# Hybrid attention and expert kernel: one instruction order replaced by another, with expert products between the heads' products of the last two images

## The chip, the cores and the metric

One NeuronCore of a Trainium2 chip. The metric is the device time of one execution in microseconds (us); the kernel before took 107.23 us (median of 3 runs, 105.71 to 107.28).

## What is computed

The input is `x`, four images of 16 x 16 pixels with 64 channels: 1024 tokens of 64 numbers, all fp32. Three layers follow each other:

```python
q, k, v = xf @ wq + bq, xf @ wk + bk, xf @ wv + bv          # 8, 8, 64 columns
x = gamma * softmax(q @ k.T) @ v + x                        # per image, 256 x 256
t = tokens(x); s = layernorm(t)
qs = einsum('bti,hij->bhtj', s, Q)                          # 8 heads
Omega = einsum('bhtj,buj->bhtu', qs, s) * tril
t = t + einsum('bhtu,bhui->bti', Omega, einsum('hij,buj->bhui', E, s))
u = layernorm(t)
p = softmax(u @ gate_w + gate_b); keep the two largest of 16, scaled to sum 1
t = t + sum_e weight_e * ((silu(u @ w1[e]) * (u @ w2[e])) @ w3[e])   # hidden 128
```

## The kernel before, in words

The work is cut into named steps, each with a number. `SCHEDULE` (line 57) is one list of all 313 steps. Every engine walks this list from front to end and issues its own instructions of each step, so the list fixes the order on every engine: TensorE (PE), VectorE (DVE), ScalarE (ACT), GpSimd (POOL) and the queue of SyncE (SP). The engines meet only at semaphores. `BANKS` (line 108) gives, in the same order, the PSUM bank of each use up to the expert stage; a use waits until the one before in its bank has been emptied (`wait_free`, line 254).

The numbers 0 to 3 are images in the first two layers. Per image the steps are: "transpose x", "project qk", "project v", "score", "max" (DVE), "exp" (ACT), "transpose prob", "attend", "residual 1" and "normalise 1" (DVE, with "rstd 1" on POOL between them), then for the heads "transpose s", "gram" (line 770), "query" (L785), "causal" (L802), "mask" (DVE L598), "carry" (L815), "within" (L827), "copy y" (ACT L459), "sum" (L842: the sum over heads), "copy sum" (ACT L465), "untranspose sum" (L699), "residual 2", "rstd 2" and "normalise 2", and "transpose s2" and "stack s2" (ACT L409), which lay the normalised tokens out for the experts. "stack x" (ACT) and "stack x lo" (DVE L501) split the transposed input in two fp32r parts.

The expert stage works on halves of 512 tokens. Half 0 is images 0 and 1, half 1 is images 2 and 3. Per half: "gate" (PE L859), "logits" (DVE L617 to L621), "gate exp" (ACT L469), "gate top" (DVE L625 to L631), "gate weights" (DVE L633 to L641), "transpose weights" (PE L865), "copy weights" (ACT L472), and "spread weights" (SP): the 32 KB of weights go to a scratch in HBM (L313) and, once that landed, come back in five chunks, each broadcast to 128 partitions as `dbc` (L322; experts 0-1, 2-3, 4-7, 8-11, 12-15). The chunks of half 1 wait for the last user of that chunk in half 0.

There are 32 units, 16 experts of half 0 and then of half 1. Unit n takes: "up" n (PE L885, two products of the tokens, into a `u1` bank, 2 of them, and a `u2` bank, 3 of them); "silu" n (ACT L480, of `u1`); "times" n (DVE L649, `u2` times the silu); "weigh" n (POOL L391, times `dbc`, into `hid`). Every fourth unit (3, 7, 11, ...) has no weigh: DVE takes `u2` times `dbc` (L655) and then times the silu (L663). "down" k (PE L904) multiplies units 2k and 2k+1 by `w3`. Limits by buffers: "up" n waits until `u2` of unit n-3 and `u1` of unit n-2 are read; "times" n waits for `hid` of unit n-4 (its `uu` slot); "silu" n for the use of unit n-3's silu. The end is "output", "add half", "store half" for half 0, and "gather" (L926), "last experts" (L936), "add rest" and "store rest" for half 1.

Which steps stand where: before, all products of the heads up to "sum" 3 stand ahead of "up" 0; "gate" 1 stands behind "up" 5, and "transpose weights" 1 behind "up" 12. TensorE switches 26 times between a step whose products are on 64 x 64 tiles ("query", "causal", "within", "up", "down") and one of another shape.

Of the kernel before, what the change touches and what calls it, by code (L numbers as in the profile page):

```python
# [49 lines left out]
def on_dve(unit):  # L50
# [12 lines left out]
     ("qk lo", 2), ("transpose e", 0), ("score", 1), ("copy e", 0), ("max", 1), ("copy prob", 0), ("project v", 2),  # L63
     ("exp", 1), ("score", 2), ("attend", 0), ("stack x lo", 3), ("max", 2), ("project v", 3), ("residual 1", 0),
     ("copy v", 2), ("transpose prob", 1), ("project qk", 3), ("exp", 2), ("copy prob", 1), ("rstd 1", 0),
     ("transpose prob", 2), ("copy prob", 2), ("attend", 1), ("qk hi", 3), ("normalise 1", 0), ("attend", 2),
     ("transpose s", 0), ("stack s", 0), ("residual 1", 1), ("gram", 0), ("qk lo", 3), ("query", 0), ("rstd 1", 1),
     ("copy gram", 0), ("normalise 1", 1), ("score", 3), ("transpose s", 1), ("copy query", 0), ("stack s", 1),
     ("gram", 1), ("causal", 0), ("copy v", 3), ("copy gram", 1), ("max", 3), ("query", 1), ("carry", 0),
     ("residual 1", 2), ("mask", 0), ("exp", 3), ("copy query", 1), ("rstd 1", 2), ("transpose prob", 3),  # L70
     ("within", 0), ("causal", 1), ("normalise 1", 2), ("mask", 1), ("copy prob", 3), ("copy y", 0), ("attend", 3),
     ("carry", 1), ("residual 1", 3), ("transpose s", 2), ("stack s", 2), ("within", 1), ("query", 2), ("sum", 0),
     ("copy y", 1), ("rstd 1", 3), ("copy sum", 0), ("sum", 1), ("normalise 1", 3), ("copy query", 2),
     ("untranspose sum", 0), ("copy sum", 1), ("residual 2", 0), ("transpose s", 3), ("gram", 2),
     ("untranspose sum", 1), ("stack s", 3), ("gram", 3), ("copy gram", 2), ("residual 2", 1), ("rstd 2", 0),
     ("normalise 2", 0), ("query", 3), ("causal", 2), ("rstd 2", 1), ("transpose s2", 0), ("normalise 2", 1),
# [10 lines left out]
     ("silu", 7), ("down", 0), ("times", 6), ("gate exp", 1), ("up", 8), ("times", 7), ("gate top", 1), ("up", 9),  # L87
     ("weigh", 6), ("down", 1), ("silu", 8), ("down", 2), ("silu", 9), ("down", 3), ("up", 10), ("silu", 10),
     ("times", 8), ("times", 9), ("weigh", 8), ("up", 11), ("up", 12), ("gate weights", 1), ("weigh", 9),
     ("silu", 11), ("times", 10), ("transpose weights", 1), ("times", 11), ("weigh", 10), ("copy weights", 1),  # L90
     ("down", 4), ("up", 13), ("silu", 12), ("up", 14), ("times", 12), ("silu", 13), ("weigh", 12), ("up", 15),
# [877 lines left out]
```

## Time and profile before

| what | us |
|---|---|
| median of 3 runs | 107.23 (105.71 to 107.28) |
| profiled execution, its own time | 103.98 |
| its span in the trace | 102.2 |
| TensorE busy in the span | 92.7 |
| VectorE, ScalarE, GpSimd busy | 69.7, 52.2, 44.2 |

Engines in the profile: PE is the matmul part of TensorE, PEld its weight loads, SPq the queue of SyncE. L885 is line 885 of the kernel. "x16" is a count of instructions; one "up" or "down" is 8 of them (x8), since an fp32 product takes two. The end of a matmul is modelled, so the time of a step is best read from its start to the start of the next.

### The profile page before, as it was taken

To read this page: it belongs to the slowest core of one execution; us is meant where nothing else is said; L and a number is where in the kernel's file an instruction comes from. 1 tells how busy PE (TensorE), PEld (TensorE's weight loads), DVE (VectorE), ACT (ScalarE), POOL (GpSimd) and SP (SyncE) were. 2 spreads that over 40 slices of the span, in tenths; PEclk is the share of its full clock that TensorE was granted. 3 is DMA by queue.
4 is the path that set the end of the run, shared out by engine and by line. 5 is a ranking of instruction groups with operands and counts; after the bars stand their busy time and mean duration, and the time that the engine had idled before them with its cause. 6 is when DMAs were issued, how large, how long until landed. Compare 5 with 4: busy or idle time off the path is not lost.

```text
span 102.2 us, 2377 instructions
## 1 busy us (share of the span) xinstructions
PE 92.7 (91%) x848; PEld 53.6 (52%) x848; DVE 69.7 (68%) x210; ACT 52.2 (51%) x105; POOL 44.2 (43%) x57
## 2 busy tenths in 40 slices
PE   0258999999999999999989999999999999999990
PEld 0047988866776876775513533322444444333590
DVE  0345898998095176387396798999967985792831
ACT  5133978477534647144675459445544744442400
POOL 5875002102002022000052969675999299956400
PEclk9999999999999999999999999999999999999996
DMA  1279995000000000000069997000599960002002
GB/s 26 11 145 215 188 180 90 3 6 0 0 0 6 0 3 0 6 0 0 13 130 353 428 417 308 13 3 19 176 385 413 426 250 0 0 0 51 6 0 51
DMA packets 9501, 11.05 MB, mean 108 GB/s; under 512 B 6002, under 2 KB 8194, under 8 KB 8722
## 3 DMA queue, kind: packets, MB, share of 16 engines
q1 hardware_dynamic: 9394, 10.86, 34.7%
q0 software_dynamic: 96, 0.04, 0.7%
q8 instruction: 7, 0.11, 0.4%
q14 instruction: 4, 0.03, 0.1%
HBM read 10.57 MB, written 0.33 MB: 107 GB/s over the span
## 4 chain that ended last, share of the span: by engine, by line
PE 67%; DMA 10%; DVE 9%; issue 4%; SPq 3%; POOL 2%; ACT 2%; DVEq 0%; POOLq 0%
PE bank L885 15%; PE bank L904 8%; PE bank L815 6%; PE bank L699 5%; DMA dbc<-dispatch_scratch 4%; DMA x_in<-in_x 4%; PE bank L827 4%; PE bank L802 4%; PE bank L785 4%; PE bank L758 4%; DVE uu L649 4%; PE bank L842 3%; POOL hid L391 2%; DMA dispatch_scratch<-dispT 2%; PE bank L926 2%
## 5 line engine op out<-in xcount | busy, mean ns | idle before, releaser
L391 POOL TENSOR_TENSOR hid<-uu,dbc 128x512 f32<-128x512 f32 x24 | 31.9, 1354 | 11.1 <-DVE uu L649 7.7
L885 PE MATMUL bank<-s2T,w_in 64*64 64x512 f32 x256 | 31.5, 596 | 0.9 <-DVE uu L649 0.7
L480 ACT ACTIVATE sil<-bank 128x512 f32<-128x512 f32 x32 | 19.0, 597 | 19.3 <-PE bank L885 19.3
L381 POOL TENSOR_TENSOR rstd<-veps,neg_half 128x2 f32<-128x2 f32 x8 | 5.6, 702 | 38.5 <-DVE veps L511 38.5
L649 DVE TENSOR_TENSOR uu<-bank,sil 128x512 f32<-128x512 f32 x24 | 16.0, 685 | 4.3 <-ACT sil L480 4.0
L885 PEld LDWEIGHTS bank<-s2T,w_in 64*64 64x64 f32 x256 | 9.8, 132 | 16.7 <-issue 12.3
L904 PE MATMUL bank<-hid,w_in 64*64 64x512 f32 x120 | 15.4, 594 | 0.1
L904 PEld LDWEIGHTS bank<-hid,w_in 64*64 64x64 f32 x120 | 4.8, 132 | 7.9 <-issue 4.6
L663 DVE TENSOR_TENSOR hid<-uu,sil 128x512 f32<-128x512 f32 (+1 forms) x9 | 8.3, 926 | 0.3
L655 DVE TENSOR_TENSOR uu<-bank,dbc 128x512 f32<-128x512 f32 x8 | 5.5, 688 | 2.7 <-DMA dbc<-dispatch_scratch 1.6
L815 PE MATMUL bank<-qs,gram 128*128 128x256 f32 x24 | 6.1, 390 | 0.0
L699 PE MATMUL bank<-ident,x_in 128*64 128x128 f32 x8 | 2.3, 417 | 4.2 <-DMA x_in<-in_x 4.2
L459 ACT ACTIVATE y<-bank 128x512 f32<-128x512 f32 x8 | 4.3, 594 | 3.4 <-PE bank L827 3.4
L598 DVE TENSOR_TENSOR omega<-bank,tri 128x512 f32<-128x512 f32 x8 | 5.2, 687 | 1.3 <-PE bank L802 1.2
L433 ACT ACTIVATE hi_part<-bank,b_col,lo_rows 128x256 fp32r<-128x256 f32 x8 | 4.1, 564 | 2.5 <-PE bank L694 2.5
L520 DVE TENSOR_SCALAR sd<-x,mv,rstd 128x128 f32<-128x128 f32 x8 | 2.4, 343 | 3.9 <-PE bank L827 3.6
L452 ACT ACTIVATE qs<-bank 128x512 f32<-128x512 f32 x8 | 4.3, 596 | 1.1 <-PE bank L785 1.1
L815 PEld LDWEIGHTS bank<-qs,gram 128*128 128x128 f32 x24 | 4.2, 190 | 1.2 <-issue 0.8
L606 DVE TENSOR_TENSOR x<-x,bank 128x128 f32<-128x128 f32 x4 | 1.2, 288 | 4.8 <-PE bank L699 4.7
L827 PE MATMUL bank<-omega,sd 64*64 64x256 f32 x64 | 4.3, 386 | 0.0
L785 PE MATMUL bank<-sT,q_in 64*64 64x256 f32 x64 | 4.3, 382 | 0.0
L802 PE MATMUL bank<-qs,sT 64*64 64x256 f32 x64 | 4.3, 382 | 0.0
(121 smaller groups left out, 139.4 us busy)
## 6 DMA issues: line engine op xcount, KB each, us to landing
dbc<-dispatch_scratch SPq DMA_DIRECT2D x6, 1024.0 KB, 8.8
dbc<-dispatch_scratch SPq DMA_DIRECT2D x4, 512.0 KB, 4.7
w_in<-in_L_ffn_w SPq DMA_DIRECT2D x3, 512.0 KB, 7.6
x_in<-in_x SPq DMA_DIRECT2D x1, 192.0 KB, 4.0
q_in<-in_L_attn_Q SPq DMA_DIRECT2D x2, 64.0 KB, 3.5
e_in<-in_L_attn_E SPq DMA_DIRECT2D x1, 128.0 KB, 3.2
out<-x SPq DMA_DIRECT2D x1, 128.0 KB, 2.0
out<-x SPq DMA_DIRECT2D x2, 64.0 KB, 1.7
```

Source lines behind the costliest of these rows:

```text
L381: nc.gpsimd.tensor_tensor(rstd[:, norm, i, :], veps[:, norm, i, :], neg_half[:], ALU.pow).then_inc(rstd_ready[norm], 1)
L391: nc.gpsimd.tensor_tensor(hid[:, i % HID], uu[:, i % UU], dbc[:, e, :], ALU.mult).then_inc(hid_done, 1)
L480: nc.scalar.activation(sil[:, i % SIL], banks[U1_BANK[i % 2]][:], ACT.Silu).then_inc(sil_done, 1)
L649: nc.vector.tensor_tensor(uu[:, i % UU], banks[U2_BANK[i % 3]][:], sil[:, i % SIL], ALU.mult).then_inc(uu_done, 1)
L663: nc.vector.tensor_tensor(hid[:, i % HID, cols], uu[:, i % UU, cols], sil[:, i % SIL, cols], ALU.mult).then_inc(hid_by_dve, 1)
L699: last = nc.tensor.transpose(bank_of(use, b)[0:src.shape[-1], tile(k)], src, ident[:])
L785: last = nc.tensor.matmul(bank_of(f"Q{half}", i)[C * g:C * (g + 1), TOKENS * m:TOKENS * (m + 1)], q_in[rows, m, g, :], sT[rows, img(i)], s ...
L802: last = nc.tensor.matmul(bank_of(f"O{g}", i)[C * part:C * (part + 1), TOKENS * d:TOKENS * (d + 1)], sT[rows, chunk], qs[rows, i % DEPTH, ...
L815: nc.tensor.matmul(bank_of(f"Y{part}", i)[:, TOKENS * d:TOKENS * (d + 1)], gram[:, i % DEPTH, 2 * d + part - 1].rearrange("p g c -> p (g c)"),
L827: last = nc.tensor.matmul(bank_of(f"Y{part}", i)[C * g:C * (g + 1), TOKENS * d:TOKENS * (d + 1)], sd[rows, i % DEPTH, d, 0, :], omega[rows ...
L885: last = nc.tensor.matmul(banks[bank[i % len(bank)]][C * c:C * (c + 1), :], w_in[rows, HIDDEN * e + C * c:HIDDEN * e + C * (c + 1)], s2T[r ...
L904: last = nc.tensor.matmul(banks[Y_BANK[r]][C * n:C * (n + 1), :], w3_in[rows, e + n, :], hid[rows, (2 * i + n) % HID], start=(e == 0), sto ...
```

## The change

The steps are the same 313, each once; their order in `SCHEDULE` is another, and with it the 78 entries of `BANKS` (still 78). "max" i gets a wait for i >= 2. The diff, cut to the parts from which the steps below are read:

```diff
 SCHEDULE = (
     [("split wqk", 0), ("transpose x", 0), ("stack x", 0), ("bias row", 0), ("bias", 0), ("stack x lo", 0),
...
-     ("max", 0), ("project qk", 1), ("stack x lo", 2), ("copy v", 0), ("project v", 1), ("stack x", 3),
-     ("project qk", 2), ("exp", 0), ("copy v", 1), ("qk hi", 1), ("qk hi", 2), ("qk lo", 1), ("transpose prob", 0),
...
-     ("gate", 0), ("mask", 2), ("causal", 3), ("logits", 0), ("mask", 3), ("gate exp", 0), ("within", 2),
-     ("gate top", 0), ("copy y", 2), ("gate weights", 0), ("carry", 3), ("within", 3), ("sum", 2),
-     ("transpose weights", 0), ("copy y", 3), ("sum", 3), ("copy weights", 0), ("spread weights", 0),
-     ("copy sum", 2), ("untranspose sum", 2), ("residual 2", 2), ("copy sum", 3), ("up", 0), ("silu", 0),
-     ("untranspose sum", 3), ("rstd 2", 2), ("residual 2", 3), ("rstd 2", 3), ("normalise 2", 2), ("up", 1),
-     ("times", 0), ("up", 2), ("normalise 2", 3), ("silu", 1), ("up", 3), ("transpose s2", 2), ("transpose s2", 3),
-     ("times", 1), ("weigh", 0), ("silu", 2), ("silu", 3), ("times", 2), ("stack s2", 2), ("weigh", 1),
-     ("times", 3), ("up", 4), ("stack s2", 3), ("silu", 4), ("up", 5), ("silu", 5), ("gate", 1), ("times", 4),
-     ("up", 6), ("up", 7), ("silu", 6), ("weigh", 2), ("weigh", 4), ("times", 5), ("logits", 1), ("weigh", 5),
...
+     ("qk lo", 0), ("score", 0), ("stack x lo", 1), ("stack x", 2), ("transpose x", 3), ("max", 0), ("stack x", 3),
+     ("project v", 0), ("project qk", 1), ("stack x lo", 2), ("stack x lo", 3), ("project v", 1), ("copy v", 0),
+     ("copy v", 1), ("project qk", 2), ("exp", 0), ("transpose prob", 0), ("qk hi", 1), ("qk hi", 2),
...
+     ("stack s2", 1), ("causal", 2), ("copy query", 3), ("copy gram", 3), ("gate", 0), ("logits", 0),
+     ("gate exp", 0), ("mask", 2), ("gate top", 0), ("causal", 3), ("up", 0), ("gate weights", 0), ("carry", 2),
+     ("within", 2), ("silu", 0), ("up", 1), ("copy y", 2), ("transpose weights", 0), ("copy weights", 0),
+     ("sum", 2), ("silu", 1), ("spread weights", 0), ("mask", 3), ("times", 0), ("carry", 3), ("copy sum", 2),
+     ("untranspose sum", 2), ("times", 1), ("within", 3), ("copy y", 3), ("residual 2", 2), ("up", 2),
+     ("rstd 2", 2), ("silu", 2), ("normalise 2", 2), ("up", 3), ("sum", 3), ("copy sum", 3), ("times", 2),
+     ("weigh", 0), ("transpose s2", 2), ("weigh", 1), ("untranspose sum", 3), ("silu", 3), ("up", 4),
+     ("stack s2", 2), ("up", 5), ("silu", 4), ("residual 2", 3), ("silu", 5), ("rstd 2", 3), ("times", 3),
+     ("times", 4), ("up", 6), ("down", 0), ("normalise 2", 3), ("weigh", 2), ("weigh", 4), ("times", 5), ("up", 7),
+     ("transpose s2", 3), ("silu", 6), ("up", 8), ("silu", 7), ("stack s2", 3), ("silu", 8), ("gate", 1),
+     ("times", 6), ("up", 9), ("weigh", 5), ("times", 7), ("down", 1), ("logits", 1), ("times", 8), ("silu", 9),
+     ("times", 9), ("weigh", 6), ("weigh", 8), ("up", 10), ("gate exp", 1), ("silu", 10), ("gate top", 1),
+     ("times", 10), ("up", 11), ("down", 2), ("weigh", 9), ("up", 12), ("gate weights", 1), ("silu", 11),
+     ("silu", 12), ("down", 3), ("up", 13), ("weigh", 10), ("down", 4), ("times", 11), ("silu", 13), ("times", 12),
+     ("transpose weights", 1), ("up", 14), ("times", 13), ("copy weights", 1), ("down", 5), ("silu", 14),
+     ("up", 15), ("silu", 15), ("up", 16), ("weigh", 12), ("times", 14), ("silu", 16), ("up", 17), ("times", 15),
+     ("weigh", 13), ("weigh", 14), ("spread weights", 1), ("silu", 17), ("times", 16), ("up", 18), ("times", 17),
+     ("up", 19), ("silu", 18), ("weigh", 16), ("up", 20), ("down", 6), ("silu", 19), ("times", 18), ("silu", 20),
...
                 if name == "max":
+                    if i >= 2:
+                        wait_emptied(dve, "S", i - 2)
                     wait_filled(dve, "S", i)
```

What stands in the parts left out, in TensorE's order. In the heads of images 0 and 1, before: "gram" 1, "causal" 0, "query" 1, "carry" 0, "transpose prob" 3, "within" 0, "causal" 1, "attend" 3, "carry" 1, "transpose s" 2, "within" 1, "query" 2, "sum" 0, "sum" 1. After: "gram" 1, "query" 1, "causal" 0, "transpose prob" 3, "carry" 0, "causal" 1, "within" 0, "carry" 1, "attend" 3, "within" 1, "transpose s" 2, "sum" 0, "sum" 1. Behind "up" 13, before: "up" 14, 15, 16, "down" 5, "up" 17, 18, "down" 6, "up" 19, 20, "down" 7, then two ups and a down in turn. After: "transpose weights" 1, "up" 14, "down" 5, "up" 15 to 20, "down" 6, "up" 21, "down" 7, "up" 22, 23, "output", "up" 24, 25, "down" 8, "up" 26, "down" 9, "up" 27, 28, "down" 10, "up" 29, 30, "down" 11 to 14, "up" 31. With the new order TensorE switches 28 times between 64 x 64 tiles and another shape.

## Rows read from the trace of the kernel before

**Rows 1.** Page of the profile, part 1: busy time of each engine in the span

```profile
PE 92.7 (91%) x848; PEld 53.6 (52%) x848; DVE 69.7 (68%) x210; ACT 52.2 (51%) x105; POOL 44.2 (43%) x57
```

**Rows 2.** Busy time by stretch: us, then each engine's busy time and (x) instructions

```profile
48.00:60.00 12.00, 11.26 (x105) 4.72 (x99) 8.16 (x25) 7.33 (x15) 5.60 (x5) 1.00 0.67 239
60.00:73.00 13.00, 12.78 (x117) 4.24 (x113) 12.22 (x34) 7.65 (x13) 9.18 (x7) 1.00 0.31 125
73.00:96.00 23.00, 23.00 (x213) 9.02 (x205) 17.27 (x27) 10.87 (x20) 18.23 (x15) 1.00 0.47 181
```

**Rows 3.** Chain that ended last, in order of time: start, us, what

```profile
23.14 1.02 PE bank L802 x16
...
39.28 0.86 PE bank L802 x16
...
73.83 0.86 PE bank L904 x8
```

**Rows 4.** Timeline of TensorE from 48 to 74 us: start, us, line, operation

```profile
48.38 0.30 PE L865 MATMUL bank<-ident,disp 128*64 128x128 f32 x1
...
51.27 1.95 PE L885 MATMUL bank<-s2T,w_in 64*64 64x512 f32 x16
53.78 1.09 PE L885 MATMUL bank<-s2T,w_in 64*64 64x512 f32 x8 [0.57 <-DVE uu L649]
...
57.27 1.06 PE L859 MATMUL bank<-gate_in,s2T 64*128 64x16 f32 x8
58.26 2.33 PE L885 MATMUL bank<-s2T,w_in 64*64 64x512 f32 x16
60.37 1.07 PE L904 MATMUL bank<-hid,w_in 64*64 64x512 f32 x8
...
62.95 3.15 PE L904 MATMUL bank<-hid,w_in 64*64 64x512 f32 x24
65.92 2.81 PE L885 MATMUL bank<-s2T,w_in 64*64 64x512 f32 x24
68.68 0.30 PE L865 MATMUL bank<-ident,disp 128*64 128x128 f32 x1
...
69.82 1.90 PE L885 MATMUL bank<-s2T,w_in 64*64 64x512 f32 x16
71.88 1.95 PE L885 MATMUL bank<-s2T,w_in 64*64 64x512 f32 x16 [0.17 <-DVE uu L649]
```

**Rows 5.** Timeline of ScalarE at the first silu

```profile
50.13 1.28 ACT L480 ACT_TABLE_LOAD   x1
```

**Rows 6.** Timeline of VectorE: parts of both gates, a weighing on DVE

```profile
47.68 0.23 DVE L640 TENSOR_TENSOR dsel<-probs,rest 128x64 f32<-128x64 f32 x1
...
59.87 0.21 DVE L617 TENSOR_TENSOR lg<-bank,gate_b_in 128x64 f32<-128x64 f32 x1
...
62.80 0.22 DVE L625 TENSOR_REDUCE gsum<-gp 128x4 f32<-128x64 f32 x1 [0.22 <-ACT gp L469]
...
67.15 1.22 DVE L640 TENSOR_TENSOR dsel<-probs,rest 128x64 f32<-128x64 f32 x1
...
68.40 0.22 DVE L641 TENSOR_TENSOR disp<-dsel,trec 128x64 f32<-128x64 f32 x1
...
69.86 1.28 DVE L663 TENSOR_TENSOR hid<-uu,sil 128x512 f32<-128x512 f32 x1
```

**Rows 7.** Timeline of VectorE and GpSimd: where the broadcast weights are waited for, and "weigh" 16

```profile
56.90 0.69 DVE L655 TENSOR_TENSOR uu<-bank,dbc 128x512 f32<-128x512 f32 x1 [1.55 <-DMA dbc<-dispatch_scratch]
...
60.75 2.97 POOL L391 TENSOR_TENSOR hid<-uu,dbc 128x512 f32<-128x512 f32 x2 [0.86 <-DMA dbc<-dispatch_scratch]
...
75.97 1.27 POOL L391 TENSOR_TENSOR hid<-uu,dbc 128x512 f32<-128x512 f32 x1
```

**Rows 8.** First stage: DVE's steps ahead of "score" 1, and "score" 1 itself

```profile
12.13 1.65 DVE L560 SCALAR_TENSOR_TENSOR qk<-bank,b_col,hi_part 128x256 fp32r<-128x256 f32 x4
...
13.09 0.47 PE L746 MATMUL bank<-qk 128*128 128x256 f32 x2
...
14.41 0.42 DVE L501 TENSOR_TENSOR xT<-bank,xT 64x256 fp32r<-64x256 f32 x1
```

More of the change, by code:

```diff
@@ L58 @@
     [("split wqk", 0), ("transpose x", 0), ("stack x", 0), ("bias row", 0), ("bias", 0), ("stack x lo", 0),
[4 rows of a table removed]
[L63 to L76, printed above, removed]
@@ L87 @@
[L87 to L91, printed above, removed]
@@ L92 @@
-     ("times", 13), ("silu", 14), ("times", 14), ("up", 16), ("down", 5), ("silu", 15), ("weigh", 13), ("silu", 16),
-     ("weigh", 14), ("up", 17), ("silu", 17), ("times", 15), ("spread weights", 1), ("up", 18), ("silu", 18),
-     ("down", 6), ("times", 16), ("up", 19), ("times", 17), ("silu", 19), ("times", 18), ("up", 20), ("weigh", 16),
-     ("times", 19), ("down", 7), ("silu", 20), ("up", 21), ("weigh", 17), ("copy half", 0), ("up", 22),
-     ("silu", 21), ("join half", 0), ("times", 20), ("weigh", 18), ("times", 21), ("silu", 22), ("down", 8),
@@ L102 @@
-     ("times", 30), ("weigh", 29), ("weigh", 30), ("down", 13), ("down", 14), ("up", 31), ("copy rest", 0),
-     ("join rest", 0), ("gather", 0), ("store half", 0), ("silu", 31), ("times", 31), ("last experts", 0),
-     ("last experts", 1), ("add rest", 0), ("store rest", 0)])
[5 rows of a table added]
+     ("score", 2), ("attend", 0), ("copy e", 0), ("project qk", 3), ("max", 2), ("exp", 1), ("residual 1", 0),
+     ("transpose prob", 1), ("project v", 3), ("exp", 2), ("transpose prob", 2), ("copy prob", 1), ("attend", 1),
@@ new lines @@
+     ("copy v", 2), ("copy prob", 2), ("attend", 2), ("rstd 1", 0), ("normalise 1", 0), ("transpose s", 0),
+     ("qk hi", 3), ("residual 1", 1), ("qk lo", 3), ("rstd 1", 1), ("gram", 0), ("stack s", 0), ("normalise 1", 1),
+     ("query", 0), ("score", 3), ("copy gram", 0), ("transpose s", 1), ("gram", 1), ("stack s", 1), ("max", 3),
+     ("copy query", 0), ("residual 1", 2), ("query", 1), ("causal", 0), ("exp", 3), ("transpose prob", 3),
+     ("copy v", 3), ("carry", 0), ("mask", 0), ("copy query", 1), ("causal", 1), ("copy gram", 1), ("rstd 1", 2),
@@ new lines @@
+     ("within", 0), ("mask", 1), ("normalise 1", 2), ("carry", 1), ("copy prob", 3), ("attend", 3), ("copy y", 0),
+     ("residual 1", 3), ("rstd 1", 3), ("within", 1), ("transpose s", 2), ("copy y", 1), ("sum", 0),
+     ("copy sum", 0), ("sum", 1), ("normalise 1", 3), ("stack s", 2), ("copy sum", 1), ("untranspose sum", 0),
+     ("transpose s", 3), ("residual 2", 0), ("gram", 2), ("rstd 2", 0), ("untranspose sum", 1), ("residual 2", 1),
+     ("query", 2), ("stack s", 3), ("normalise 2", 0), ("copy gram", 2), ("copy query", 2), ("rstd 2", 1),
@@ new lines @@
+     ("join half", 0), ("silu", 22), ("weigh", 17), ("weigh", 18), ("times", 21), ("output", 0), ("silu", 23),
+     ("weigh", 20), ("up", 24), ("silu", 24), ("times", 22), ("up", 25), ("silu", 25), ("weigh", 21), ("down", 8),
+     ("times", 23), ("times", 24), ("up", 26), ("add half", 0), ("times", 25), ("down", 9), ("weigh", 22),
+     ("silu", 26), ("weigh", 24), ("up", 27), ("times", 26), ("silu", 27), ("up", 28), ("silu", 28), ("down", 10),
+     ("times", 27), ("up", 29), ("weigh", 25), ("weigh", 26), ("silu", 29), ("up", 30), ("down", 11), ("down", 12),
@@ L107 @@
+     ("times", 28), ("down", 13), ("store half", 0), ("times", 29), ("weigh", 28), ("silu", 30), ("weigh", 29),
+     ("times", 30), ("down", 14), ("weigh", 30), ("up", 31), ("join rest", 0), ("copy rest", 0), ("silu", 31),
+     ("gather", 0), ("times", 31), ("last experts", 0), ("last experts", 1), ("add rest", 0), ("store rest", 0)])
 U1_BANK, U2_BANK, Y_BANK, OUT_BANK = (0, 1), (2, 3, 4), (5, 6), (7, 0)
 BANKS = (
-    0, 1, 2, 3, 4, 5, 6, 7, 0, 1, 2, 3, 4, 5, 6, 0, 3, 1, 2, 4, 0, 5, 6, 7, 3, 4, 2, 5, 1, 3, 4, 5, 6, 7, 1, 3,
@@ L110 @@
[L110 to L111 removed]
+    0, 1, 2, 3, 4, 5, 6, 7, 0, 1, 2, 3, 4, 5, 7, 6, 0, 3, 1, 2, 4, 7, 5, 6, 0, 2, 1, 5, 3, 0, 2, 5, 4, 7, 3, 4,
+    0, 1, 2, 5, 6, 3, 0, 4, 1, 7, 2, 3, 0, 5, 6, 7, 4, 1, 3, 2, 0, 5, 6, 4, 7, 1, 3, 6, 4, 5, 7, 5, 7, 6, 5, 7,
+    7, 6, 5, 7, 7, 7)
 USES = {"bias": ["bias"], "transpose x": ["xT"], "project qk": ["q", "k"], "transpose e": ["eT"], "project v": ["v"],
```

10 lines of the change are left out of this document (2 added, 8 removed), and 4 rows, old and new, of the table SCHEDULE.

## The prediction

> **What bounds the kernel now.** I read the busy shares first, then the busy time by stretch, then TensorE's timeline against the chain that ended last. In the page TensorE is busy 92.7 us of 102.2, and no other engine passes 70 [rows 1]. From 73 to 96 us it is busy all 23 us; from 48 to 73 it misses under a us, and there VectorE is nearly full too, 12.22 of 13 us between 60 and 73 [rows 2]. So the kernel is bound by TensorE, and a new order of the same steps can only give back time in which TensorE issues nothing, or cost more of it.
>
> How much is that? Ends of matmuls are modelled, so I take starts. With nothing in the way an "up" or a "down" takes 0.86 us (8 instructions in the chain, which goes from start to start) [rows 3]. Two ups from 51.27 would end at 52.99 and the next starts at 53.78: 0.79 lost. From 58.26 to 60.37, two ups with a change of shape ahead: 2.11 for 1.88, 0.23 lost. Three downs from 62.95 to 65.92: 2.97 for 2.58, 0.39. Three ups from there to 68.68: 2.76 for 2.58, 0.18. Two from 69.82 to 71.88: 2.06 for 1.72, 0.34 [rows 4]. Together 1.9 us, all between 51 and 72. That is the most that this reorder can take from the expert stage; 2% of the profiled 103.98 is 2.1 us.
>
> **What the change moves.** The instruction sets are the same on each engine, so the sum is: switches of shape, holes closed, holes opened.
>
> *Switches of shape.* "causal" takes 1.02 us behind a product of another shape and 0.86 behind "query", which has its own shape [rows 3]: 0.16 per change. 28 changes instead of 26 give +0.3. Bounds: 0, if they fall where TensorE waits anyway, and 2 x 0.37 = +0.7, when the whole rest of a matmul is exposed (8 matmuls of an up last 1.09 in the timeline against 0.86 from start to start, 0.23, and the 0.16 of the change on top). I take 0.3, since both switches added stand in the head stage, where TensorE has no holes.
> The Trainium skill ("TensorEngine Tiling (Array Packing)", Key Properties) says that a change of the tiling mode drains TensorE. It gives no price; by it the term is anywhere up to the full drain, so +0.7 instead of +0.3, and 1.02 against 0.86 here shows a partial one.
>
> *First stage.* "stack x lo" 3, a DVE instruction of 0.42 us that ran at 14.41, now stands ahead of "copy v" 0, hence ahead of "qk lo" 1. "qk lo" 1 and 2 ran from 12.13, and "score" 1 followed at 13.09, right after the first two of the four [rows 8]. I take it that DVE had 0.1 to spare ahead of them, so "score" 1 comes 0.3 later: +0.3. Below, 0, if the max and exp behind it, now relieved of the same 0.42, catch up before "transpose prob" 2; above 0.42. The new wait of "max" 2 is for "exp" 0, finished some us before: 0; behind it on DVE stand residuals, and only for "max" 3 ("exp" 1) could it bite, also long done. In the head stage "sum" 1 follows "within" 1 with only "transpose s" 2 and "sum" 0 between, while "copy y" 1 takes two ACT instructions: +0.1, bounds 0 and 0.4.
>
> *The hole of 0.79.* Before, ACT loads a table for the silu at 50.13 for 1.28 us, just when "up" 0 to 2 fill their banks [rows 5], and silu, times and so "up" 3 come late. Now "silu" 0 follows "gate exp" 0 with causal, carry and within products of images 2 and 3 for TensorE to do. The load is hidden: -0.8. What is late next is "copy y" 2, in ACT's queue behind that load and "silu" 0, and "sum" 2, "copy weights" 0 and the SP queue's store behind it. By my count the load ends about 45, "within" 2 about 46.9, so the queue is free in time; "sum" 2 follows its copies at once: +0.2 (bounds 0 and 0.8, should the load start late).
>
> *First weights.* "gate" 0 stands one "carry" earlier, and the mask of image 3 is behind the weights, but two ups, the two added switches and the 0.4 of above lie ahead of "transpose weights" 0: I get it at 47.8 against 48.38 [rows 4]. The chunks land 0.5 us earlier than before: for "times" 3 at 56.4 instead of 56.9, for "weigh" 4 at 60.2 instead of 60.75 [rows 7]. "up" 6 needs "times" 3, and DVE has "residual 2" 3 just before: +0.2, bounds 0 and 0.6.
>
> *Second weights.* This is where the order pays for its ups. "gate" 1 moves from behind 6 ups to behind 9 and one down, and "transpose s2" 3 waits for "normalise 2" 3, which now stands behind "times" 4. By my count "gate" 1 ends at 62.1 (before it began at 57.27 [rows 4], with its logits only at 59.87 [rows 6], held up by two multiplications on DVE). Then "logits" 0.7, "times" 8 and 9 1.3, with the table load and exp of ACT beside them, and "gate top", "times" 10 and "gate weights" 5.2 (before, 62.80 to 68.62 with two multiplications between [rows 6], less one of 0.69): 69.3, and with ACT's load, which can begin only behind "silu" 9, some 0.9 later. "transpose weights" 1 comes at about 70.2 against 68.68. Behind it stand "up" 14, which needs "times" 11, and "down" 5, which needs `hid` of unit 11, a DVE weighing of up to 1.28 us behind "gate weights" 1 [rows 6]. TensorE, arriving at 70.0, waits 0.2 for the weights, 0.3 at "up" 14, 0.4 at "down" 5. Six ups in a row follow, 0.86 us each, where DVE needs four of 0.69 [rows 7] and one of about 1.2 (1.28 at 69.86 [rows 6]) for four units, 0.99 each: another 0.3 at "up" 19. Holes opened: 1.2; the four of the old order in this stretch (0.23, 0.39, 0.18, 0.34) go: -1.1. Net +0.1, bounds -1.1 (TensorE never waits) and +2.5 (rival two).
>
> *The rest.* From 73 us on TensorE had no hole; with ups ahead of downs units are ready earlier, and the tail behind "up" 31 is the same: 0. "output" and "store half" come earlier and are not on the path.
>
> Sum: 0.3 + 0.3 + 0.1 - 0.8 + 0.2 + 0.2 + 0.1 = +0.4, and my walk through the second weights came out 0.2 to 0.7 above this balance, so I take +0.6: 104.6 us against the profiled execution's 103.98. Scaled to the median (107.23 / 103.98 = 1.031), 107.9 us. The profiled execution is 1.7 to 3.2% below the three runs, more than the change is worth; I scale, since nothing shows where those runs lost it.
>
> **Rivals.** *One, the holes close.* If DVE gets its lead (units 0 to 2 multiplied before the weights land, 0.5 us earlier), TensorE never waits behind 51 us: -1.9 + 0.3 for the switches = -1.6: 102.4, scaled 105.6, 1.5% faster. For it: TensorE has spare head products just where ACT's load sat. Against it: DVE's 12.22 us in 13 [rows 2] are the same instructions in the new order, and two normalisations of image 3 were moved into that stretch. To pass 2% it needs the first stage too.
>
> *Two, slower: the second weights come late.* Place: "gate top" and "gate weights" 1 on DVE, with POOL weighing beside them. `dsel` took 0.23 us at the first gate and 1.22 at the second [rows 6], with nothing else different than POOL's weighs. Four instructions of that chain read two SBUF tensors as it does; if each lost 1 us (two did not, before) the chain grows by some 2.3. Then "transpose weights" 1 is at 72.5, "up" 14 and "down" 5 wait 2.3 more, and the chunk for "times" 19, which came 8.5 us behind the transposition in the first half (48.38 to 56.90) [rows 4, 7], lands at 81, when "times" 19 is due at 79. It decides from a transposition later than 70.8, since 70.8 + 8.5 = 79.3. Sum 0.6 + 2.3 = +2.9: 106.9, scaled 110.2, 2.8% slower. For it: "weigh" 16 ran at 75.97 [rows 7], with little between landing and use even before. Against it: POOL is idle for 3.8 of the 13 us, and "down" 6 stands far behind.
> The Trainium skill ("SBUF — State Buffer", on the shared port pair) says that a DVE instruction with two SBUF inputs contends with a GpSimd instruction that reads SBUF and that the loser is blocked for the whole instruction. By this rule, the trace agrees: 1.22 is 0.23 and most of one weigh.
>
> *Three, the change doesn't do what it says:* the early ups have to wait for banks ("up" 0 for "copy query" 3) or just trade places, and nothing else moves: +0.3 for the switches, 104.3, scaled 107.5.
>
> **How the numbers follow.** Forecast (+0.6, with its own range of -0.8 to +2.0 us) 0.52; rival one 0.18; rival two 0.16; rival three 0.14. Faster than 2% needs rival one and more, a third of it and a little of the rest: 0.08. Slower than 2% is most of rival two and a little of the forecast's upper end: 0.17. Within 2%, about what a measurement of this kernel can tell from no change: 0.75. Range: from rival one's 105.6, less 0.3 for the spread of runs, to 109.9, which leaves out rival two's upper half: 105.3 to 109.9.
>
> **What would show it.** Right: no table load within 2 us ahead of "up" 2; the wait of "up" on `uu` at 53.8 gone; "transpose weights" 0 before 48.4 and "transpose weights" 1 behind 69.5; holes at "up" 14 and "down" 5; "causal" at 1.02 twice more often; from 78 us on TensorE without a hole. Wrong: TensorE dense from 50 us on (rival one), or `dsel` and its like at over 1 us several times with a hole of 2 us near 72 (rival two), or a hole in the head stage that I costed at 0.1.

## The result, and where the time went

The changed kernel took 105.75 us at the median of 20 runs (104.86 to 106.56), the kernel before 105.22 in 20 runs (103.65 to 109.54). The ratio is 1.0137, with an interval of 1.0107 to 1.0167: slower by 1.4%, a loss clear of the noise and less than 2%. The ratios of this document compare fast runs alone, since executions of both kernels now and then fall into a slower state, and so they are not the ratios of the medians. Run later again beside other kernels, the changed one came to 1.0111 (1.0038 to 1.0184). The profiled execution took 105.73, its span is 103.9.

The busy line of the profile's page, to be read against [rows 1], and the busy time by stretch, against [rows 2] (us; PE, PEld, DVE, ACT, POOL with their instructions; granted clock, DMA share, GB/s):

```profile
PE 93.5 (90%) x848; PEld 53.3 (51%) x848; DVE 68.8 (66%) x210; ACT 51.9 (50%) x105; POOL 44.2 (42%) x57
```

```profile
48.00:60.00 12.00, 11.06 (x110) 5.87 (x114) 8.37 (x24) 5.30 (x12) 5.60 (x6) 1.00 0.74 272
60.00:73.00 13.00, 12.27 (x107) 4.40 (x103) 11.32 (x35) 7.44 (x12) 8.12 (x7) 1.00 0.18 76
73.00:96.00 23.00, 22.75 (x212) 8.22 (x208) 16.67 (x26) 10.81 (x19) 18.88 (x15) 1.00 0.51 191
```

TensorE has the same 848 matmuls and loses time in the same two stretches, only more of it: it is busy for 11.06 us instead of 11.26 and for 12.27 instead of 12.78, and it loses a quarter of a us behind 73. Its timeline says where (start, us, line, operation; in brackets the idle time before and what ended it). Lines of the matmuls are one higher than before: L886 is "up", L905 "down", L866 "transpose weights", L828 "within", L860 "gate", L937 "last experts".

```profile
31.41 1.09 PE L828 MATMUL bank<-omega,sd 64*64 64x256 f32 x16
...
41.26 1.06 PE L860 MATMUL bank<-gate_in,s2T 64*128 64x16 f32 x8
...
47.56 0.27 PE L866 MATMUL bank<-ident,disp 128*64 128x128 f32 x1
48.05 1.09 PE L843 MATMUL bank<-y,e 128*64 128x128 f32 x16 [0.22 <-ACT y L458]
...
51.59 1.90 PE L886 MATMUL bank<-s2T,w_in 64*64 64x512 f32 x16
...
55.15 1.95 PE L886 MATMUL bank<-s2T,w_in 64*64 64x512 f32 x16
57.98 1.09 PE L886 MATMUL bank<-s2T,w_in 64*64 64x512 f32 x8 [0.88 <-DVE uu L656]
...
66.58 1.04 PE L905 MATMUL bank<-hid,w_in 64*64 64x512 f32 x8
68.34 1.09 PE L886 MATMUL bank<-s2T,w_in 64*64 64x512 f32 x8 [0.73 <-ACT sil L479]
...
71.94 0.30 PE L866 MATMUL bank<-ident,disp 128*64 128x128 f32 x1
72.17 1.09 PE L886 MATMUL bank<-s2T,w_in 64*64 64x512 f32 x8
...
73.93 3.67 PE L886 MATMUL bank<-s2T,w_in 64*64 64x512 f32 x32
77.85 1.95 PE L886 MATMUL bank<-s2T,w_in 64*64 64x512 f32 x16 [0.25 <-DVE uu L650]
...
99.48 1.95 PE L937 MATMUL bank<-w_in,hid 128*128 128x64 f32 x16
```

The same of the kernel before, beside [rows 4]: "transpose s" 2, "carry" 2, "gate" 0, ups 4 and 5, "last experts".

```profile
31.07 0.38 PE L699 MATMUL bank<-ident,sd 128*128 128x128 f32 x2
...
40.57 1.46 PE L815 MATMUL bank<-qs,gram 128*128 128x256 f32 x6
41.96 1.06 PE L859 MATMUL bank<-gate_in,s2T 64*128 64x16 f32 x8
...
55.39 1.95 PE L885 MATMUL bank<-s2T,w_in 64*64 64x512 f32 x16
...
97.80 1.95 PE L936 MATMUL bank<-w_in,hid 128*128 128x64 f32 x16
```

Ups 0 to 3 now run among the heads' products (the first at 43.17), and the hole of 0.79 at "up" 3 is gone. Four others have come, worked out from starts as before. "sum" 2 starts 0.49 behind "transpose weights" 0, where the other transposition of weights takes 0.23 to its successor (71.94 to 72.17): 0.26. Ups 4 and 5 take 2.83 to the next, where the same two took 1.88 before (55.39 to 57.27): 0.95 at "up" 6. "down" 2 takes 1.76 for 0.86: 0.90 at "up" 12. Ups 15 to 18 take 3.92 for 3.44: 0.48 at "up" 19. The sum is 2.6 against 1.9 before, 0.66 more.

The whole account needs one common point. In both lists "transpose s" 2 and "within" 1 stand next to each other, with the same products ahead of this pair. From the first of the two to "last experts" the kernel before took 97.80 - 31.07 = 66.73 us and the changed one 99.48 - 31.41 = 68.07, which is 1.34 more, or 1.3% of the span:

- 0.35 ahead of "gate" 0: 41.26 - 31.41 = 9.85 against 9.50, which is 41.96 - 31.07 less the 1.39 of "carry" 2; that one stood ahead of "gate" 0 and is behind it now. The two added changes of shape stand here, at the pair and behind it.
- 0.66 behind "gate" 0 in the holes.
- 0.33 behind "gate" 0 between steps without a hole: 99.48 - 41.26 = 58.22 against 97.80 - 41.96 + 1.39 = 57.23 is 0.99 more, holes included. Both lists have 16 changes of shape there, so it isn't their number. "transpose s2" 2 and 3, which stood together (54.80 to 55.39, 0.59), now stand apart and take 0.82 (54.44 to 54.89 and 60.71 to 61.08); the other 0.1 I can't assign.

From "score" 1 to the pair the changed kernel took 0.37 less (13.80 to 31.41 against 13.09 to 31.07), and "score" 1 itself came 0.71 later: 1.34 - 0.37 + 0.71 = 1.68, the distance between the two "last experts". The order alone doesn't make the 0.71: the same kernel executed again had "score" 1 at 12.85. It comes from a pace of TensorE in the first stage that changes at another time in each execution (last section).

What ended the two large holes stands in the other engines' timelines: VectorE ahead of "up" 6, ScalarE ahead of "up" 12.

```profile
54.70 2.51 POOL L390 TENSOR_TENSOR hid<-uu,dbc 128x512 f32<-128x512 f32 x2 [1.99 <-DMA dbc<-dispatch_scratch]
```

```profile
56.24 0.99 DVE L510 TENSOR_SCALAR veps<-mv 128x2 f32<-128x2 f32 x1
57.15 0.68 DVE L656 TENSOR_TENSOR uu<-bank,dbc 128x512 f32<-128x512 f32 x1
```

```profile
43.41 1.28 ACT L479 ACT_TABLE_LOAD   x1
...
64.83 1.28 ACT L468 ACT_TABLE_LOAD   x1
...
66.40 1.28 ACT L479 ACT_TABLE_LOAD   x1
67.69 1.08 ACT L479 ACTIVATE sil<-bank 128x512 f32<-128x512 f32 x2
```

`veps`, two numbers per partition, takes 0.17 us elsewhere and 0.99 here, beside the second of GpSimd's two weighings from 54.70, and both end at 57.2. "times" 3 is right behind it, and "up" 6 needs that. At the second gate ScalarE is 2.85 us in two table loads and an exp between them (64.83 to 67.68); "silu" 10 stands behind them, "up" 12 needs it, and behind "up" 10 TensorE has only "up" 11 and one "down" to do meanwhile. Before, three downs stood in one row there [rows 4].

### The profile page after: what moved, and what is told of

Same layout as the page of the kernel before. It is cut to its first block, busy times and chain, and to the rows that moved or that the text cites. A ratio compares the mean times of both kernels' runs of the same rounds, so it can differ in the third digit from the quotient of the medians.

```text
span 103.9 us, 2379 instructions
## 1 busy us (share of the span) xinstructions
PE 93.5 (90%) x848; PEld 53.3 (51%) x848; DVE 68.8 (66%) x210; ACT 51.9 (50%) x105; POOL 44.2 (42%) x57
## 4 chain that ended last, share of the span: by engine, by line
PE 81%; DMA 4%; ACT 3%; DVE 3%; issue 3%; SPq 3%; ACTq 0%
PE bank L886 23%; PE bank L905 11%; PE bank L700 7%; PE bank L816 6%; PE bank L843 4%; PE bank L828 4%; PE bank L803 4%; PE bank L786 4%; DMA x_in<-in_x 4%; PE bank L759 3%; PE bank L860 2%; PE bank L927 2%; PE bank L937 2%; PE bank L772 2%; PE bank L747 2%
## 5 line engine op out<-in xcount | busy, mean ns | idle before, releaser
L886 PE MATMUL bank<-s2T,w_in 64*64 64x512 f32 x256 | 31.8, 596 | 1.9 <-DVE uu L656 0.9
L886 PEld LDWEIGHTS bank<-s2T,w_in 64*64 64x64 f32 x256 | 9.1, 132 | 17.0 <-issue 9.8
L905 PE MATMUL bank<-hid,w_in 64*64 64x512 f32 x120 | 15.1, 589 | 0.0
L905 PEld LDWEIGHTS bank<-hid,w_in 64*64 64x64 f32 x120 | 4.8, 133 | 8.1 <-issue 7.2
L664 DVE TENSOR_TENSOR hid<-uu,sil 128x512 f32<-128x512 f32 (+1 forms) x9 | 7.1, 800 | 0.3
L843 PE MATMUL bank<-y,e 128*64 128x128 f32 x64 | 4.2, 278 | 0.2 <-ACT y L458 0.2
L828 PE MATMUL bank<-omega,sd 64*64 64x256 f32 x64 | 4.3, 386 | 0.0
L559 DVE SCALAR_TENSOR_TENSOR qk<-bank,b_col,hi_part 128x256 fp32r<-128x256 f32 x8 | 3.4, 476 | 1.3 <-ACT hi_part L432 1.3
L843 PEld LDWEIGHTS bank<-y,e 128*64 128x64 f32 x64 | 3.5, 136 | 1.4 <-issue 1.4
```

The lines of the kernel that those rows point to most:

```text
L664: nc.vector.tensor_tensor(hid[:, i % HID, cols], uu[:, i % UU, cols], sil[:, i % SIL, cols], ALU.mult).then_inc(hid_by_dve, 1)
L828: last = nc.tensor.matmul(bank_of(f"Y{part}", i)[C * g:C * (g + 1), TOKENS * d:TOKENS * (d + 1)], sd[rows, i % DEPTH, d, 0, :], omega[rows ...
L843: last = nc.tensor.matmul(bank_of("RT", i)[C * d:C * (d + 1), 0:P], e2[:, m, :], y[:, i % DEPTH, :, d, m, :], start=(m == 0), stop=(m == P ...
L886: last = nc.tensor.matmul(banks[bank[i % len(bank)]][C * c:C * (c + 1), :], w_in[rows, HIDDEN * e + C * c:HIDDEN * e + C * (c + 1)], s2T[r ...
L905: last = nc.tensor.matmul(banks[Y_BANK[r]][C * n:C * (n + 1), :], w3_in[rows, e + n, :], hid[rows, (2 * i + n) % HID], start=(e == 0), sto ...
```

## Experiments

The theories: **A**, the loss is in the new order of the expert stage and the last two images, not in the first stage and the heads of images 0 and 1. **A1**, the hole at "up" 12 is missing cover for ScalarE's two table loads. **C**, the hole at "up" 6 is VectorE's `veps` shut out by a GpSimd weighing. The rivals: **B**, the loss is in the head order; **D**, "times" 3 waits for its weights; **F**, "residual 2" 3 stands too early. Others are told with the run that they belong to. For the old hole at "up" 3 there are two: **L**, ScalarE's table load made it, and **M**, VectorE's order did. The two lists hold the same steps up to the 92nd, in another order, so heads and rests can be joined; in every kernel below the entries of `BANKS` go with the new order, and every one has the added wait of "max". The joint is just ahead of the pair of the account, so both added changes of shape are in the rest. Beside the ratios the text gives the time from the pair to "last experts" in the run's trace, to be read against 66.73 before and 68.07 after.

**Old head, new rest.** The first 92 steps of before, the others of after.

```diff
- SCHEDULE = after[:92] + after[92:]
+ SCHEDULE = before[:92] + after[92:]
```

> Order of before up to "residual 1" 3 (the first 92 steps, banks renamed so that the last users agree), order of after from there on. Theory A (the time is lost in the expert stage: 0.95 us at "up" 6 and 0.90 us at "up" 12 in the trace of after, against holes of 1.9 us in all before): little changes, ratio to before 1.009 to 1.012, both holes still there. Rival B (the time is lost in the first stage and the heads of images 0 and 1, where after is 0.5 us behind at "sum" 0): ratio 1.004 to 1.007.

**New head, old rest.**

```diff
- SCHEDULE = before[:92] + before[92:]
+ SCHEDULE = after[:92] + before[92:]
```

> The opposite: order of after for the first 92 steps, order of before from there on. Theory A: ratio 1.002 to 1.005, the holes of before at 53.8 to 71.9. Rival B: 1.008 to 1.011. Together with the other half the two ratios should add up to about 1.4%, if nothing couples the parts.

With the old head 1.0202 (1.0128 to 1.0277), with the new head 1.0012 (0.9972 to 1.0052). From the pair on they took 68.64 and 66.81. The loss is in the rest, B falls; the first ratio is above what A expected (1.009 to 1.012), and the interval of the second leaves the head at most 0.5%. The old head with the new rest shows all the holes of after and two more by their rows, 0.28 at "transpose s2" 3 and 0.25 at "up" 8. The new head with the old rest has the hole of before at "up" 3, 0.58 by its row, and one of 0.72 at "transpose weights" 1, with less lost at the products ahead of it. Its "score" 1 started at 13.67, that of the changed kernel executed again at 12.85, with the same order of the head.

**The same kernel again**, the changed one, as a control beside the following ones:

> The changed kernel itself, as a measure of the others on the same chip: ratio to before 1.011 to 1.017. The holes at "up" 6 and "up" 12 are there again; the step from 0.21 to 0.12 us per 256 columns in the first stage may stand at another step, since it stood at three different times in five traces.

1.0111. Its trace has the same holes: 0.49 at "up" 6 (0.88 in the profiled execution), 0.73 at "up" 12, 0.25 at "up" 19, by their rows. From the pair on it took 67.68, 0.39 less than the profiled execution of the same kernel. That is the scale by which single traces are to be read here.

**A down more ahead of "up" 12.** Was the hole ScalarE's two loads with too little beside them?

```diff
- ("down", 2), ("weigh", 9), ("up", 12), ("gate weights", 1), ("silu", 11), ("silu", 12), ("down", 3), ("up", 13),
+ ("down", 2), ("weigh", 9), ("down", 3), ("up", 12), ("gate weights", 1), ("silu", 11), ("silu", 12), ("up", 13),
```

> The order of after with one step moved on TensorE: "down" 3 stands ahead of "up" 12. Theory A1 ("up" 12 waits for "silu" 10, which stands behind two table loads of ACT, and only one down covers them): "down" 3 fills the hole of 0.90 us, "up" 12 starts where it did and everything behind it up to "transpose weights" 1 stands 0.8 us earlier; the time falls by 0.4 to 0.8 us, ratio 1.006 to 1.010. Rival A2 (VectorE's gate chain sets "transpose weights" 1 and all behind it, as forecast): the hole moves behind it, ratio within 0.2% of 1.0137.

```profile
61.50 1.09 PE L886 MATMUL bank<-s2T,w_in 64*64 64x512 f32 x8 [0.25 <-DVE uu L650]
...
67.00 1.90 PE L905 MATMUL bank<-hid,w_in 64*64 64x512 f32 x16
68.76 2.00 PE L886 MATMUL bank<-s2T,w_in 64*64 64x512 f32 x16
```

1.0038 (0.9977 to 1.0098). The two downs take 1.76 together, and "up" 12 follows them without a wait of note. From "up" 8 to "last experts" the trace has 98.91 - 61.50 = 37.41 us against 99.48 - 61.08 = 38.40 in after: 0.99 less, the hole and a little. So A1 holds for what made the hole. That the kernel became faster isn't shown. The intervals of this run and of the control overlap, and from the pair on this execution took 67.96 against 68.07 and 67.68, because it had lost more ahead of "up" 8, where the order is the same: 1.00 at "up" 6 and 0.38 at "transpose s2" 3, by their rows.

**The other way round: the cover taken from the kernel before.** Its three downs in a row are spread among ups.

```diff
- ("down", 1), ("silu", 8), ("down", 2), ("silu", 9), ("down", 3), ("up", 10), ... ("up", 11), ("up", 12),
+ ("down", 1), ("silu", 8), ("silu", 9), ("up", 10), ... ("down", 2), ("up", 11), ("down", 3), ("up", 12),
```

> The order of before with "down" 2 and "down" 3 moved behind "up" 10 and "up" 11, so that only one down covers ACT's two table loads around "gate exp" 1, as in the changed kernel. Theory A1 (the cover is what "up" 12 of the changed kernel lacks): a hole of 0.8 to 1.6 us at "up" 10, which waits for "silu" 8; later holes shrink in part; ratio 1.003 to 1.010. Rival A2 (VectorE's gate chain sets the end of this stretch): "transpose weights" 1 and everything behind it stand where they did, ratio 0.998 to 1.002.

```profile
63.58 1.07 PE L905 MATMUL bank<-hid,w_in 64*64 64x512 f32 x8
65.36 1.09 PE L886 MATMUL bank<-s2T,w_in 64*64 64x512 f32 x8 [0.72 <-ACT sil L479]
```

ScalarE has its two loads at 61.85 and 63.42 and "silu" 8 at 64.71, for which "up" 10 waits; the hole appears where there had been 0.39: 1.78 for 0.86, 0.92. A1 is confirmed in both kernels. The time: 1.0042 (1.0002 to 1.0082), 0.4 us. From "down" 1 to "last experts" the trace is 0.38 longer (98.81 - 63.58 = 35.23 against 97.80 - 62.95 = 34.85), so of the 0.53 added by the hole 0.15 came back in smaller holes behind it. Ahead of "down" 1 this execution lost 0.87 at "up" 7, where the order is that of before; from the pair on it took 67.84.

**`veps` freed from the weighing.** In the changed kernel, "weigh" 1 goes behind "rstd 2" 3 in GpSimd's queue.

```diff
- ("weigh", 0), ("transpose s2", 2), ("weigh", 1), ... ("rstd 2", 3), ("times", 3),
+ ("weigh", 0), ("transpose s2", 2), ... ("rstd 2", 3), ("weigh", 1), ("times", 3),
```

> The order of after with one step moved on GpSimd: "weigh" 1 stands behind "rstd 2" 3, so no weigh runs beside the last instruction of "residual 2" 3 on VectorE (0.99 us there against 0.17 elsewhere), which stands ahead of "times" 3. Theory C (that instruction was blocked by the weigh, and this made "up" 6 late): it takes 0.17 us, "times" 3 starts at about 56.4 instead of 57.15, "up" 6 0.75 us earlier; "down" 0, whose product of unit 1 comes later, waits up to 0.5 us: time 0 to 0.4 us less. Rival D ("times" 3 waits for its broadcast weights): the instruction is short, but "times" 3 starts at 57.1 as before; time the same or 0.4 us more.

```profile
56.01 0.17 DVE L510 TENSOR_SCALAR veps<-mv 128x2 f32<-128x2 f32 x1
56.09 0.69 DVE L656 TENSOR_TENSOR uu<-bank,dbc 128x512 f32<-128x512 f32 x1
...
58.02 1.92 DVE L519 TENSOR_SCALAR s<-x,mv,rstd 128x128 f32<-128x128 f32 x2
```

```profile
54.91 3.10 PE L886 MATMUL bank<-s2T,w_in 64*64 64x512 f32 x24
58.78 1.09 PE L905 MATMUL bank<-hid,w_in 64*64 64x512 f32 x8 [0.76 <-POOL hid L390]
```

C holds: `veps` is back at 0.17, "times" 3 starts at 56.09 without waiting for a DMA (D falls), and "up" 6 follows "up" 5 at once. The traces with "weigh" 1 in its old place say the same. In the changed kernel, the control, the old head and the down moved, `veps` took 0.99, 0.59, 0.89 and 1.11 us, ended each time within 0.03 us of the end of the second weighing, and the hole at "up" 6 was 0.95, 0.55, 0.86 and 1.06.

And the edit brought nothing: 1.0153 (1.0096 to 1.0209), and 68.25 from the pair on. "down" 0 now waits for "weigh" 1, the 0.76 in the next row, so that from "up" 4 to "down" 0 it is 3.87 us against 3.71 in the changed kernel. The two `s` of "normalise 2" 3 take 1.92 beside the weighings, against 0.96 in the changed kernel; but they took 1.93 and 2.03 with the old head and with the down moved too, so this isn't the edit's doing alone. GpSimd is the third party of this stretch, where `veps`, `s` and `hid` all depend on when its weighings run.

**"residual 2" 3 behind "times" 4**, with the down moved as above.

```diff
- ("up", 5), ("silu", 4), ("residual 2", 3), ("silu", 5), ("rstd 2", 3), ("times", 3), ("times", 4), ("up", 6),
+ ("up", 5), ("silu", 4), ("silu", 5), ("times", 3), ("times", 4), ("residual 2", 3), ("weigh", 1), ("rstd 2", 3),
```

"weigh" 1 moves in the list too, but GpSimd's own order stays: both weighings ahead of "rstd 2" 3. One entry of `BANKS` is 7 instead of 5.

> As the kernel with "down" 3 ahead of "up" 12 (ratio 1.004), and "residual 2" 3 with its "rstd" stands behind "times" 4 instead of ahead of "times" 3. Theory F (what costs at "up" 6 is VectorE's order): "up" 6 starts 0.9 us earlier, and "transpose s2" 3 waits for its normalised tokens instead, a hole of 1 us or more at about 60; ratio 1.003 to 1.010. Rival G (that hole was free to close): no hole over 0.4 us before 66, ratio 0.994 to 0.999.

```profile
62.43 0.44 PE L700 MATMUL bank<-ident,s 128*128 128x128 f32 x2 [2.79 <-DVE s L519]
```

```profile
59.00:63.00 4.00, 1.08 (x10) 0.20 (x2) 3.20 (x5) 0.69 (x2) 3.13 (x3) 1.00 0.79 332
63.00:68.00 5.00, 4.88 (x28) 2.46 (x32) 3.13 (x7) 1.27 (x3) 3.84 (x3) 0.66 0.01 5
68.00:74.00 6.00, 6.00 (x44) 1.85 (x40) 3.96 (x22) 4.23 (x6) 2.93 (x3) 0.72 0.00 1
```

1.0538 (1.0452 to 1.0623), the largest loss of the study. Ups 4 to 6 are dense (24 matmuls from 54.97), as F had it, and the hole comes back threefold at "transpose s2" 3; the expected ratio was 1.003 to 1.010. Then the clock: TensorE was busy 1.08 of the 4 us to 63, and the granted clock behind it was 0.66 and 0.72, a mixture of its two levels (1.2 and 2.4 GHz). By the missing shares that is an estimated 5 x 0.34 + 6 x 0.28 = 3.4 us. Between the same starts, "gate" 1 and "up" 15, the trace gives 3.0: 14.19 (64.14 to 78.33) against 11.19 with the down moved alone (62.52 to 73.71), of the 4.8 by which "last experts" is later (103.70 against 98.91).

**Early ups in the kernel before.** Only the idea of the change in the old order: "up" 0 ahead of "sum" 3, "up" 1 behind it, their silus with them, and "times" 0 ahead of "residual 2" 2.

```diff
- ("sum", 3), ("copy weights", 0), ... ("copy sum", 3), ("up", 0), ("silu", 0), ... ("up", 1), ("times", 0),
+ ("up", 0), ("copy weights", 0), ("silu", 0), ("sum", 3), ... ("up", 1), ... ("times", 0), ("residual 2", 2),
```

> The idea of the change alone, put into the order of before: "up" 0 and "silu" 0 stand ahead of "sum" 3, "up" 1 ahead of "untranspose sum" 2, "times" 0 ahead of "residual 2" 2 (banks of the last sums changed so that the ups find theirs free). All else is the order of before. Theory A (the two early ups are good, since ACT's table load is covered; what costs is where the second gate stands afterwards): the hole of 0.79 us at "up" 3 is gone, the holes behind 60 us are those of before; ratio 0.992 to 0.998. Rival E (products ahead of the last sums cost as such, since the sums and so the second gate come later and VectorE is full): holes of over 1 us between 60 and 72 us, ratio 1.003 to 1.012.

```profile
54.71 0.44 PE L700 MATMUL bank<-ident,s 128*128 128x128 f32 x2 [0.84 <-DVE s L519]
55.64 0.44 PE L700 MATMUL bank<-ident,s 128*128 128x128 f32 x2 [0.49 <-DVE s L519]
56.33 3.64 PE L886 MATMUL bank<-s2T,w_in 64*64 64x512 f32 x16 [0.25 <-DVE uu L650]
59.90 1.06 PE L860 MATMUL bank<-gate_in,s2T 64*128 64x16 f32 x8
```

1.0118 (1.006 to 1.0176). The hole at "up" 3 is gone, and the normalised tokens of images 2 and 3, which had been ready in time, are waited for twice. In this execution the clock then fell (0.54 from 56.3 to 60): two ups took 3.57 from start to start instead of 1.88. "gate" 1 stands at 59.90 instead of 57.27, and the clock has 1.7 of that. E holds in that ups ahead of the last sums push these back, and with them the residuals, the normalisations and the second gate. Its holes of over 1 us between 60 and 72 did not come, and a part of the loss is the clock's: of the runs that enter the ratio, four had a mean granted clock of 1.00 and took 104.78 to 105.11, three had 0.98 and took 105.96 to 106.23.

**What made the old hole at "up" 3?** My prediction had put it on ScalarE's table load at 50.13 (theory L). Against it: "silu" 0 was done at 52.02, but VectorE took it up only at 52.95, behind the first normalisation (theory M). Three kernels, all in the order of before: the table loaded early by a silu of one column that nobody reads; "times" 0 ahead of "normalise 2" 2; and both.

```diff
 nc.scalar.activation(gp[:], lg[:], ACT.Exp).then_inc(gexp_done, 1)
+if i == 0:
+    nc.scalar.activation(warm[:], b_col[:, 0:1], ACT.Silu)
```

> The order of before with one instruction more on ScalarE: a silu of one column per partition behind "gate exp" 0, whose result nobody reads, so that the table for the silu is loaded near 44 us and not at 50.13. Theory L (the prediction's: the load makes silu, times and "up" 3 late): "up" 3 starts 0.5 to 0.8 earlier than at 53.78 and the time falls by 0.3 to 0.8 us, ratio 0.992 to 0.997. Theory M (VectorE's order: "times" 0 stands behind "normalise 2" 2 and started at 52.95, when silu 0 had been done at 52.02 for 0.9 us): "silu" 0 starts near 51.1 instead of 51.42, "times" 0 stays at 52.95, "up" 3 stays within 0.2 of 53.78, ratio 0.998 to 1.002.

```diff
- ("normalise 2", 2), ("up", 1), ("times", 0), ("up", 2), ("normalise 2", 3),
+ ("times", 0), ("normalise 2", 2), ("up", 1), ("up", 2), ("normalise 2", 3),
```

> The order of before with "times" 0 ahead of "normalise 2" 2 on VectorE, nothing else. Theory M (VectorE's order makes the hole at "up" 3): "times" 0 starts at 52.5 and "up" 3 at 53.3, 0.4 to 0.5 earlier; "transpose s2" 2 needs the normalisation at about 53.8 and still follows "up" 3 without a wait; time down by 0.1 to 0.5 us, ratio 0.995 to 0.999. Theory L (the table load makes it): "up" 3 within 0.2 of 53.78, ratio 0.998 to 1.002.

> Both edits of the two runs before: the silu's table loaded behind "gate exp" 0, and "times" 0 ahead of "normalise 2" 2. Theory M: as with "times" 0 moved alone, "up" 3 at 53.3, the early table gives nothing on top, ratio 0.995 to 0.999. If each is half of the cause: "up" 3 at 53.0 (two ups without a hole), the hole of 0.79 gone and the time down by 0.5 to 0.8 us, ratio 0.992 to 0.995. A version that beats both kernels would be this one. Theory L: as with the early table alone.

The early table (its timelines of ScalarE and TensorE; L889 is "up" there, and everything in this execution stands some 3.2 us later from the heads on, as the last section tells, so that only distances are read):

```profile
47.29 1.28 ACT L471 ACT_TABLE_LOAD   x1
...
54.29 0.60 ACT L482 ACTIVATE sil<-bank 128x512 f32<-128x512 f32 x1 [1.00 <-PE bank L889]
```

```profile
53.17 1.09 PE L889 MATMUL bank<-s2T,w_in 64*64 64x512 f32 x8
...
56.97 1.09 PE L889 MATMUL bank<-s2T,w_in 64*64 64x512 f32 x8 [0.57 <-DVE uu L653]
```

"times" 0 first (TensorE; L886 is "up"):

```profile
50.26 1.09 PE L886 MATMUL bank<-s2T,w_in 64*64 64x512 f32 x8
...
54.57 0.66 PE L700 MATMUL bank<-ident,s 128*128 128x128 f32 x4
```

With the table loaded 7 us ahead of it, "silu" 0 waits for its product, and still "up" 3 starts 3.80 behind "up" 0; before it was 3.79. The load cost "up" 3 nothing. With "times" 0 first ups 1 to 3 are dense (24 matmuls from 51.54), "up" 0 to "transpose s2" 2 takes 4.31 us instead of 4.81, and the early table adds nothing to that (50.66 to 54.97, 4.31 again). Theory M holds, L falls. From "up" 0 to "last experts" the trace is 0.41 shorter (47.40 against 47.81), no more than two traces of one kernel differ. The times don't show it: 1.001 (0.9944 to 1.0075) for the early table and 1.004 (0.9995 to 1.0084) for both; for "times" 0 alone no ratio came out, its six runs lay between 103.84 and 108.66 beside 103.31 to 109.07 of the kernel before. No version of the study beats the kernel before by anything that these runs can measure.

## Why the forecast held, and where its steps failed

The forecast was +0.6 us on the profiled execution, no change by 2% and slightly slower; measured +1.4%, within its range and at more than twice its centre. Its frame held: the instruction sets are equal, so the result is a balance of TensorE's holes and changes of shape.

- **Switches of shape, +0.3: held**, in size and in place. Both stand ahead of "gate" 0, and there the changed kernel lost 0.35. (The upper bound of 2 x 0.37 doesn't follow from its rows, which give 0.39 for one.) The 0.33 between the steps behind "gate" 0 is another thing, and the prediction has no term for it.
- **First stage, +0.3, and "sum" 1, +0.1: failed.** The step "DVE had 0.1 to spare ahead of them, so 'score' 1 comes 0.3 later" didn't happen. In the control, where the pace rose as early as in the kernel before (11.6 us), "score" 1 stood 4.35 behind the first score, against 4.34. Behind "score" 1 the head even gave back 0.37. "score" 1 was late by 0.71 in the profiled execution for another reason, below.
- **The hole of 0.79, -0.8: right size, wrong cause.** It closed, and the silu's table was loaded at 43.41, much as forecast. But "silu, times and so 'up' 3 come late" behind the load was wrong: the load had been hidden already, and VectorE's order made the hole. In the changed list "times" 0 and 1 stand ahead of "residual 2" 2, so the term came true by luck.
- **First weights: mis-sized.** "transpose weights" 0 at 47.56 against the forecast 47.8. "up" 6 was given +0.2 with bounds of 0 and 0.6; it measured 0.95. I counted VectorE's instructions at the durations of before, when `veps` ran without a weighing beside it. Rival two had that very mechanism, at another place: I looked for it among instructions with two SBUF inputs at the second gate. `veps` and `s` have one (what else `s` reads is one number per partition), and took 0.99 and 0.96, and up to 2.49 for the two `s`, with "residual 2" 3 moved. The Trainium skill ("SBUF — State Buffer", "SBUF: two separate sides") names a second class beside these, VectorE instructions in a mode that uses both ports, and counts `tensor_scalar` among the operations that can enter one. Both are `tensor_scalar`, and the trace agrees as far as it goes: `veps` ended with the weighing. In which mode they ran no row says.
- **Second weights, +0.1: right sum, wrong rows.** The 1.2 forecast as holes at the weights, "up" 14, "down" 5 and "up" 19 came as 0.48 at "up" 19 alone, so with the four old holes gone the term measured +0.2. In their place stands 0.90 at "up" 12, which the prediction doesn't have: it charged ScalarE's loads to the gate chain ("some 0.9 later") and not to "silu" 10, which is in the queue behind them. Because TensorE had lost that and the 0.95, it came to "transpose weights" 1 at 71.94 (70.2 forecast; 0.7 of the difference is that of "score" 1), when the weights were ready, and there and at "up" 14 and "down" 5 it didn't wait.
- **"sum" 2, +0.2: held**, 0.26.
- **Rival two** (1 us on each of four instructions of the gate): `lg`, `probs` and `dsel` took 0.54, 0.63 and 0.58 instead of some 0.2, about 1.1 together, without effect, since "transpose weights" 1 didn't wait. "times" 19 did wait 1.45 us for its weights, at 80.50, with TensorE dense: the point named, 70.8, was passed, the chunk came 8.56 behind the transposition (8.5 forecast), and three products stood between "up" 20 and "up" 22, the first that needed "times" 19.
- **Rival one** (all holes close) fell, and rival three (nothing but the switches) too. The scale to the median was wrong in size: 1.031 came from three runs, and 20 runs put the kernel before at 105.22. Most of the distance between 107.9 and 105.75 is this.

Added up behind "score" 1, where the pace no longer differs, the terms measured 0.35 (switches) - 0.37 (first stage) - 0.79 + 0.26 + 0.95 + 0.24 (the holes) + 0.33 (between the steps) = +0.97. That this lies near +0.6 is in part luck: for the first stage and "sum" 1 the forecast had +0.4 where the head gave back 0.37, and at "up" 6 and between the steps it missed 0.75 and 0.33 the other way.

## What to carry to other kernels

Before a stall is put on the most visible instruction beside it, compare when the needed data was ready with when the consumer began: here 0.9 us between the silu's end and "times" 0 spoke against the table load, in the trace that was at hand. When steps are moved, cost each engine's queue with what the neighbours will be doing then: a two-number instruction grew by 0.8 us beside a GpSimd weighing, and two table loads with an exp between them took ScalarE 2.85 us, which independent matmuls have to cover ahead of the first product that needs what follows them. In a stretch where three engines are nearly full a hole closed at one product can be found again at the next, as that of "up" 6 at "down" 0; follow it to the end of the kernel before it is counted.
